# Toeplitz scratch written in sixteen parts, GpSimd's lo pass placed behind the next pairs, and a reordered beginning

## What was changed

Four things change. The write of `toeplitz_rows`, one transfer on SyncE's queue at step 3, becomes sixteen transfers on ScalarE's queue, one every four steps from step 12 on, each of 8 of the 128 copies of all 32 rows. In the mixing, GpSimd's lo pass of a group also waits until the next group's pairs are done, and VectorE forms pairs three groups ahead where it was two. In the beginning, GpSimd does the memsets of `v_lo`, `bias_rows` and the constant row of `qk_stacked` after its first power, once the first rows are normalised; ScalarE makes the high halves of the query and key weights and the biases ahead of its steps; VectorE makes the low halves at other steps (query and key weights at -20, biases at -17, value weights at -12 where all stood at -15). The second batch of x is loaded by a transfer of its own ahead of the rest.

```diff
--- before.py
+++ after.py
@@ -56,6 +56,7 @@
 FIRST_THIRDS = 2
 T_PAD = P + D
 T_WIDTH = 2 * T_PAD + 1
+ROW_PARTS = 16
 KS = P // 16
 W320 = THIRDS
 
@@ -230,7 +231,7 @@
             return bank(kind, b, i)[:].rearrange("p (c t) -> p c t", c=KC)
 
 
-        s_x = [sem("x_first_loaded"), sem("x_rest_loaded")]
+        s_x = [sem(f"x_loaded_{n}") for n in ("first", "second", "rest")]
         s_tab, s_small, s_bias = sem("tables_loaded"), sem("small_loaded"), sem("bias_loaded")
         s_wload = [sem(f"weight_loaded_{n}") for n in ("c", "qk", "v", "o")]
         s_pset = sem("constant_step")
@@ -283,8 +284,9 @@
                 sp.dma_start(wqk32, wd[:, 0:2 * D]).then_inc(s_wload[1], 16)
                 sp.dma_start(wv32, wd[:, 2 * D:3 * D]).then_inc(s_wload[2], 16)
                 sp.dma_start(wo32, wo.rearrange("(c p) n -> p c n", p=P)).then_inc(s_wload[3], 16)
+                sp.dma_start(X[:, TT:2 * TT], x_tiles[:, TT:2 * TT]).then_inc(s_x[1], 16)
                 sp.wait_ge(s_wload[2], 16)
-                sp.dma_start(X[:, TT:], x_tiles[:, TT:]).then_inc(s_x[1], 16)
+                sp.dma_start(X[:, 2 * TT:], x_tiles[:, 2 * TT:]).then_inc(s_x[2], 16)
                 sp.dma_start(k32, kpad).then_inc(s_k, 16)
 
                 def max_rows(n):
@@ -314,11 +316,6 @@
                     n = plan.quad(m, -12)
                     if n is not None:
                         stacks(n)
-                    if m == 3:
-                        sp.wait_ge(s_klo, 1)
-                        sp.dma_start(t_rows[:, :, 0:2 * T_PAD],
-                                     k_halves.rearrange("g h w -> g (h w)").unsqueeze(1).to_broadcast([XG, P, 2 * T_PAD])
-                                     ).then_inc(s_rows, 16)
                 sp.wait_ge(s_cT, 16 * KC)
 
             @block.gpsimd
@@ -328,11 +325,14 @@
                 pool.memset(half[:], -0.5)
                 pool.memset(nmax[:], 0.0)
                 pool.memset(v_hi[:], V_SCALE)
-                pool.memset(v_lo[:], 0.0)
                 written(pool.memset(units[:], C_SCALE))
-                written(pool.memset(bias_rows[2 * DH:, :], 0.0))
-                pool.memset(stack[3 * DH:3 * DH + 1, :, 1], MAX_SCALE).then_inc(s_const, 1)
-                pool.wait_ge(s_const, 1)
+
+                def rest_of_constants():
+                    pool.wait_ge(s_xn, TT)
+                    written(pool.memset(v_lo[:], 0.0))
+                    written(pool.memset(bias_rows[2 * DH:, :], 0.0))
+                    pool.memset(stack[3 * DH:3 * DH + 1, :, 1], MAX_SCALE).then_inc(s_const, 1)
+                    pool.wait_ge(s_const, 1)
 
                 def power(v_, out, waited, done, b):
                     pool.wait_ge(waited, b + 1)
@@ -352,6 +352,8 @@
                     b = plan.batch(m, -26)
                     if b is not None:
                         power(ve, rstd, s_var, s_rstd, b)
+                        if b == 0:
+                            rest_of_constants()
                     for b in plan.after(m, "wo", 1, 2):
                         power(ve2, rstd2, s_var2, s_rstd2, b)
                     for t in range(TT):
@@ -511,6 +513,14 @@
                     act.dma_start(ctxn[:, b % 2], ctx_in[b:b + 1].rearrange("a (t p) d -> p (a t) d", p=P)
                                   ).then_inc(s_ctxn[b % 2], 16)
 
+                def write_rows(n):
+                    if n == 0:
+                        act.wait_ge(s_klo, 1)
+                    of = slice(n * P // ROW_PARTS, (n + 1) * P // ROW_PARTS)
+                    act.dma_start(t_rows[:, of, 0:2 * T_PAD],
+                                  k_halves.rearrange("g h w -> g (h w)").unsqueeze(1).to_broadcast(
+                                      [XG, P // ROW_PARTS, 2 * T_PAD])).then_inc(s_rows, 16)
+
                 def halves_of_weights(job, dst, src, scale):
                     act.wait_ge(s_wload[job], 16)
                     nc.scalar.activation(dst[:], src, ACT.Copy, scale=scale).then_inc(s_whi, 1)
@@ -580,7 +590,7 @@
                     if b == 0 and t == 0:
                         act.wait_ge(s_wlo, W_O)
                     if b == B // 2 and t == 0:
-                        act.wait_ge(s_rows, 16)
+                        act.wait_ge(s_rows, 16 * ROW_PARTS)
                     nc.scalar.activation(vT[:, :, b, t * P:(t + 1) * P], chunks("vT", b, t), ACT.Copy,
                                          scale=KV_SCALE).then_inc(s_vT, 1)
 
@@ -588,10 +598,10 @@
                 load_ctx(0)
                 load_ctx(1)
                 halves_of_weights(0, wc_hi, wc32, WC_SCALE)
+                halves_of_weights(1, wqk_hi, wqk32, WD_SCALE)
+                bias_high()
                 for m in steps:
                     if m == -17:
-                        halves_of_weights(1, wqk_hi, wqk32, WD_SCALE)
-                        bias_high()
                         halves_of_weights(2, wv_hi, wv32, WD_SCALE)
                     if m == -2:
                         halves_of_weights(3, wo_hi, wo32, WO_SCALE)
@@ -615,6 +625,8 @@
                     for b in plan.after(m, "sk", TT - 1, 3):
                         if b + 2 < B:
                             load_ctx(b + 2)
+                    if m % 4 == 0 and 0 <= m // 4 - 3 < ROW_PARTS:
+                        write_rows(m // 4 - 3)
 
             @block.vector
             def _(dve):
@@ -643,7 +655,7 @@
                     nc.vector.tensor_scalar(ve_[:], mv_[:, :, 1], EPS, None, ALU.add).then_inc(done, 1)
 
                 def moments(b, t):
-                    if t == 0 and b < 2:
+                    if t == 0 and b < 3:
                         dve.wait_ge(s_x[b], 16)
                     return nc.vector.bn_stats(stats[:, t, :], tile_of(b, t))
 
@@ -782,11 +794,12 @@
                         half_of_weights(1, wc_lo, wc32, wc_hi, WC_SCALE)
                         dve.wait_ge(s_small, 32)
                         written(nc.vector.tensor_scalar(bc_sb[:], bc_sb[:], X_SCALE * WC_SCALE, None, ALU.mult))
-                    if m == -15:
                         half_of_weights(2, wqk_lo, wqk32, wqk_hi, WD_SCALE)
+                    if m == -17:
                         bias_low()
                         dve.wait_ge(s_tab, 16)
                         nc.vector.tensor_copy(ident_bf[:], ident)
+                    if m == -12:
                         half_of_weights(5, wv_lo, wv32, wv_hi, WD_SCALE)
                     if m == 0:
                         dve.wait_ge(s_khi, 1)
@@ -952,7 +965,7 @@
             with nc.Block() as block:
                 @block.sync
                 def _(sp):
-                    sp.wait_ge(s_rows, 16)
+                    sp.wait_ge(s_rows, 16 * ROW_PARTS)
                     for g in range(XG):
                         if g >= TR:
                             sp.wait_ge(s_y, (g - TR + 1) * KC)
@@ -994,6 +1007,7 @@
                 def _(pool):
                     for g in range(XG):
                         pool.wait_ge(s_kvhi, g + 1)
+                        pool.wait_ge(s_kv, min(g + 2, XG))
                         nc.gpsimd.tensor_tensor(kv_lo[:, g % KR], kv32[:, g % 2], kv_hi[:, g % KR],
                                                 ALU.subtract).then_inc(s_kvlo, 1)
 
@@ -1030,9 +1044,10 @@
 
                     pairs(0)
                     pairs(1)
+                    pairs(2)
                     for g in range(XG - 1):
-                        if g + 2 < XG:
-                            pairs(g + 2)
+                        if g + 3 < XG:
+                            pairs(g + 3)
                         if g:
                             sums(g - 1)
                         weigh(g)
```

## The program it belongs to

```python
x = x + attn(layernorm(x))       # C = xn @ W_c + b_c, rotary on the first 64 of 128 columns; q, k, v = split(C @ W_d + b_d)
                                 # 16 heads of 32, softmax(q k^T / sqrt(32)) v, then @ W_o + b_o
x = x + mix(layernorm(x), ctx)   # per group of 8 positions: kv[i, j] = v_i * ctx_j; y = causal convolution of kv with k
                                 # (by FFT) + kv * skip; out_j = sum_i y[i, j] * ctx_i
x = x + ffn(layernorm(x))        # weights of 4096 x 512 unpacked from 4-bit codes and scales; gelu(gate) * up, then down
```

## The kernel as it stood

| what | value |
|---|---|
| time, median of 3 runs | 1742.01 us (1735.13 to 1742.65) |
| profiled execution: time, span | 1740.31 us, 1738.4 us |
| TensorE (PE) busy | 1508.1 us, 87% of the span |
| VectorE (DVE) busy | 1255.2 us, 72% |
| ScalarE (ACT) busy | 577.5 us, 33% |
| GpSimd (POOL) busy | 329.6 us, 19% |
| stretch 80 to 100 us | every engine busy 0.00 us, DMA share 0.97 |
| stretch 200 to 300 us (attention) | PE 86.81, DVE 93.20 us busy, DMA share 0.39 |
| stretch 540 to 600 us (mixing) | PE 48.57, DVE 60.00, POOL 30.81 us busy |
| feed-forward | from about 745 us to the end |

### Profiler output for the unedited kernel

How to read it: one execution, slowest core, us unless ns; L and a number is a source line. 1 busy time by engine, 2 the same in 40 slices (tenths; PEclk the granted TensorE clock), 3 DMA queues, 4 the chain that set the end, 5 groups by cost and what they waited for, 6 DMA issues and landing times.

```text
span 1738.4 us, 22782 instructions
## 1 busy us (share of the span) xinstructions
PE 1508.1 (87%) x8624; PEld 747.6 (43%) x8624; DVE 1255.2 (72%) x1785; ACT 577.5 (33%) x896; POOL 329.6 (19%) x209
## 2 busy tenths in 40 slices
PE   3237888867888876788999999999999999999998
PEld 2225666543333334343444444444444444444443
DVE  4338999857999999866758568478477487586544
ACT  2336777742222221333223223232233233232221
POOL 2225666654544541000000000000000000000000
PEclk9768999997999997899999999999999999999999
DMA  6773443304111110201101002002011011000001
GB/s 226 175 179 111 120 141 104 105 22 109 32 35 31 31 31 1 73 0 37 37 1 48 26 1 71 4 11 62 0 35 39 2 37 37 1 1 1 25 25 49
DMA packets 59976, 90.16 MB, mean 52 GB/s; under 512 B 4660, under 2 KB 37940, under 8 KB 59352
## 3 DMA queue, kind: packets, MB, share of 16 engines
q1 hardware_dynamic: 56816, 80.25, 16.3%
q10 hardware_dynamic: 3048, 8.41, 1.5%
HBM read 61.31 MB, written 27.26 MB: 51 GB/s over the span
## 4 chain that ended last, share of the span: by engine, by line
PE 53%; DVE 5%; ACT 1%; issue 0%; DVEq 0%; ACTq 0%
PE ff_p_gate L1267 18%; PE ff_p_down L1283 17%; PE ff_p_up L1267 17%; DVE ff_w_lo L1166 1%; DVE ff_hidden L1394 0%; DVE ff_gated L1391 0%; DVE weights L854 0%; DVE ctx_transposed L1370 0%; DVE ff_tanh_arg L1386 0%; DVE ff_hidden_lo L1399 0%; ACT ff_hidden_hi L1340 0%; ACT ff_tanh L1337 0%; DVE sign_bits L843 0%; DVE ff_stats L882 0%; DVE ff_cubic L1385 0%
## 5 line engine op out<-in xcount | busy, mean ns | idle before, releaser
L1267 PE MATMUL ff_p_gate<-ctx_transposed,norm_t 128*128 128x512 f16 x1024 | 308.8, 383 | 9.0 <-DVE ff_w_lo L1166 5.4
L1267 PE MATMUL ff_p_up<-ctx_transposed,norm_t 128*128 128x512 f16 x1024 | 305.1, 380 | 0.2 <-DVE ff_hidden L1394 0.2
L979 PE MATMUL p_conv<-pairs_hi,toeplitz_halves 128*128 128x512 f16 x640 | 197.0, 382 | 54.3 <-issue 42.0
L1283 PE MATMUL ff_p_down<-norm_t,ff_hidden_hi 128*128 128x512 f16 x512 | 194.7, 380 | 3.2 <-DVE residual L1364 3.0
L1267 PE MATMUL ff_p_gate<-ctx_transposed,ff_w_lo 128*128 128x512 f16 x512 | 196.4, 384 | 0.0
L1283 PE MATMUL ff_p_down<-ff_w_lo,ff_hidden_hi 128*128 128x512 f16 x512 | 194.8, 380 | 0.0
L1283 PE MATMUL ff_p_down<-norm_t,ff_hidden_lo 128*128 128x512 f16 x512 | 194.7, 380 | 0.0
L1267 PE MATMUL ff_p_up<-ctx_transposed,ff_w_lo 128*128 128x512 f16 x512 | 194.0, 379 | 0.0
L1332 ACT ACTIVATE ff_cubic<-ff_p_gate 128x512 f32<-128x512 f32 x128 | 76.3, 596 | 349.0 <-PE ff_p_gate L1267 349.0
L1385 DVE TENSOR_SCALAR ff_cubic<-ff_cubic 128x512 f32<-128x512 f32 x128 | 54.5, 426 | 184.8 <-ACT ff_cubic L1332 184.3
L343 POOL TENSOR_TENSOR p_lo<-p,p_hi 128x512 f16<-128x512 f32 x128 | 152.9, 1199 | 164.2 <-ACT p_hi L572 163.8
(11 more groups left out here) (145 smaller groups left out, 2480.7 us busy)
## 6 DMA issues: line engine op xcount, KB each, us to landing
qk_rows<-qk SPq DMA_DIRECT2D x96, 128.0 KB, 2.0
qk_stacked<-qk_rows SPq DMA_DIRECT2D x64, 192.0 KB, 2.7
codes<-packed SPq DMA_DIRECT2D x16, 768.0 KB
code_scales<-scales SPq DMA_DIRECT2D x16, 768.0 KB
toeplitz_rows<-norm_t SPq DMA_DIRECT2D x1, 10240.0 KB, 54.2
toeplitz_halves<-toeplitz_rows SPq DMA_DIRECT2D x32, 256.0 KB, 3.1
ctx_natural<-ctx_natural_in ACTq DMA_DIRECT2D x8, 512.0 KB, 3.7
ctx_transposed<-ctx_t ACTq DMA_DIRECT2D x4, 1024.0 KB, 6.4
```

The lines of the kernel that those rows point to most:

```text
L979: last = nc.tensor.matmul(pY[r][:, c * PAIRS:(c + 1) * PAIRS], toe[:, g % TR, half, cols], v_[:, g % KR, pairs_of], start=(n == 0), stop=( ...
L1267: last = nc.tensor.matmul(bank[:], w[:, r, hc // 2, third, e, cols], x_[:, q, e, tokens], start=(m == 0), stop=(m == 11))
L1283: last = nc.tensor.matmul(pD[t][:], h_[:, k % 2, tile], w[:, r, hc // 2, 2, hc % 2, :], start=(hc == 0 and m == 0), stop=(hc == HC - 1 and ...
```

## On the chip

New time over old: 0.9453, so faster.

The changed kernel takes 1645.38 us (median of 4 runs, 1642.19 to 1649.86); the kernel before takes 1742.33 us (median of its 4 runs). The ratio of the mean times is 0.9453, 95% interval 0.9418 to 0.9487: 5.5% faster.

A forecast was written before the change was run, and what follows sets the result against it. It took TensorE to bound the untouched feed-forward and VectorE to set the mixing's period, with one standstill in attention; savings of 42 + 7 + 44 = 93 us from 1742 gave 1649 us, 8 times in 10 between 1630 and 1682.

The forecast's parts named there:

- The sum: Whole kernel: 42 us from attention, 7 from the beginning and 44 from the mixing, 93 us off 1742, giving 1649 us.
- the pairs hardly advance: Mixing: VectorE's pairs take 3.86 us because they make little progress while GpSimd's lo pass runs.
- 4.07 us of lo fit beside sums and weighing: Mixing: GpSimd's lo pass, moved behind the next pairs, fits beside about 4.5 us of VectorE's other work; period about 6.8 us.
- Strongest way to a slower kernel: Mixing: the lo pass holds up the sums, 10.8 us per group, about 1771 us; slower by over 0.5% given 0.04.
- behind the 10 MB of Toeplitz rows in the same queue: Attention: the small transfer of a quad's row maxima waits 50.1 us there, and nothing else can run meanwhile.
- that wait goes: Attention: writing the rows in sixteen parts on ScalarE's queue, one every four heads, removes the 50.1 us stall.
- The term of 42 us: Attention: net gain of about 42 us from removing the 50.1 us stall, after giving back an estimated 8 us.
- The 8 us given back: Attention: estimated cost of moving the same bytes beside the heads' stacking transfers and of ScalarE issuing them.
- the 50.1 us of the one wait: Attention: the single standstill before the change, while a quad's row of maxima waits for its small transfer.
- Beginning: 7 us, and all after it: Beginning: the first query and key product, at 26.83 us before, starts about 7 us earlier, and everything behind it too.

## Afterwards

### Why the prediction was right

**The main cause of the measured outcome** is two waits of about equal worth that the change takes away. In the mixing, VectorE's pairs no longer run beside GpSimd's lo pass: they take 2.28 us instead of 3.86 in each of 32 groups, and the mixing 228.9 us instead of 273.7. Taking GpSimd's wait out again alone brought the pairs back to 3.85 us and the kernel to 1697.84 us. In the attention, the 10 MB of Toeplitz rows, once one transfer and now sixteen parts on another queue, no longer stop the heads for 50 us: the heads take 282.6 us instead of 322.2. With the old beginning put back, so that the attention differed from the kernel before by the rows alone, they took 283.4 us; with the rows put back into one transfer, still on ScalarE's queue, the kernel took 1673.50 us. The rest, 7.0 us, is the beginning.

**The sum.** The prediction was 1649 us from three terms, 42 us in the attention, 7 in the beginning and 44 in the mixing. The traces show 39.6, 7.0 and 44.8, and the median is 1645.38. The traces account for 90.3 us, the medians are 97 us apart: the traced execution of the changed kernel was the slowest of its four, and no trace places the difference.

**Mixing: "the pairs hardly advance" beside the lo pass, and 4.07 us of lo fit beside sums and weighing.** Both held: the pairs took 2.28 us alone, and lo (4.08 us), sums (2.27) and weighing (2.34) were unchanged beside each other. The period was forecast as about 6.8 us and is 6.66. The Trainium skill states, in "SBUF — State Buffer", section "SBUF: two separate sides", that VectorE operations with two operands in SBUF and a GpSimd operation that reads SBUF share a pair of ports under an exclusive lock, and that the one that starts second is blocked outright. The traces agree, to within 0.13 us: in the kernel before, the pairs, which read both operands from SBUF, took the 1.71 us that lo still had to run and then 2.15 us, where alone they take 2.28; the sums (one operand) and the weighing (one of two operands in PSUM) were not slowed by lo. What the prediction did not see is that moving the lo pass back is not enough by itself: with the lo pass moved but the pairs formed only two groups ahead, the convolution started late in every other group, the mixing took 247.0 us, 18.1 of the 44.8 us were missing, and the kernel took 1666.13 us. Three groups ahead without moving the lo pass gained nothing (274.0 us).

**Strongest way to a slower kernel: lo holds up the sums as it held up the pairs.** It did not; the sums stayed at 2.27 us with lo beside them, so the 1771 us forecast for that case stayed far off.

**Attention: the maxima wait "behind the 10 MB of Toeplitz rows in the same queue", and in parts on another queue "that wait goes".** The wait did go (the longest is now 3.9 us), but this step had its cause only in part. In the kernel before, the row of maxima was ready at 61.24 us and was issued only at 111.42 us; TensorE went on at 113.84. So it did not stand in the queue behind the rows: SyncE, which issues in the order of its program, was held up ahead of it, first in issuing a later quad's operand writes behind the rows (38.73 us; the lines stand in the last section), then until 110.59 us for these to land. No run issues the maxima ahead of these writes, so what that alone would give is open. And the shared queue is the smaller part. With the rows in one transfer on ScalarE's queue the small transfers still took 10.9 us instead of 2.0 to land, and the attention 306.7 us, 15.5 less than before; with the sixteen parts in SyncE's queue it took 292.6 us, 29.6 less, and the kernel 1656.65. The term of 42 us fits all the same, because the change did both at once. The Trainium skill states in "DMA: Bandwidth & Descriptors", section "Issuing engines are not separate DMA queues", that transfers issued by different engines end up on the same 16 DMA engines and interleave. The trace agrees: beside the one transfer on ScalarE's queue the DMA share was 1.00, and the small transfers of SyncE's queue were slow to land.

**The 8 us given back.** Heads 12 to 83, beside which the parts are written, took 171.0 us against 161.6 for the same heads before: 9.4 us back. Where it goes is in part argued: the stacking transfers land in a median of 4.7 us in the stretch from 66 to 125 us, where their median over the kernel before is 2.7, and beside heads 12 to 83 TensorE's waits for the row of maxima add up to 12.6 us instead of 5.2. The three other kernels with the same rows took 170.7 to 175.7 us for these heads, so the 8 us were too small by 1 to 6. The stall itself gave 48.4 us, less than the 50.1 us of the one wait: the quad of heads 4 to 7 took 7.3 us instead of 55.7.

**Beginning: 7 us, and all after it.** The first query and key product came 7.5 us earlier, the first head 7.0 us. With the old beginning put back alone, heads started 6.9 us later, the mixing 8.1 us later, and the span was 8.1 us longer: the pipeline behind does not take the lead back.

### What to carry to other kernels

Where a transfer of many megabytes runs beside small ones that a pipeline waits for, try to cut it and spread it over the steps first; giving it another queue helps too, but here it recovered about half of what cutting did (15.5 us against 29.6). Look also at what the issuing engine's program does between the data being ready and its transfer being issued: the wait can lie there. When two engines' instructions overlap, compare the duration of each with its duration alone or with a sibling of the same size: an instruction of the bounding engine that got longer by nearly the length of the overlap (here 1.58 of 1.71 us) is likely blocked, and a run without the overlap settles it. Ordering the other engine's work to fall beside other instructions cost those nothing here. When such an order delays an operand, give its consumer one more group of lead, else a part of the gain turns into a new wait.

### What the runs showed that I had not expected

With the rows written in one transfer on ScalarE's queue, small transfers in another queue took about three to five times as long (7.7 us against 2.7, 10.9 against 2.0), while the large one took 55.5 us against 54.2 in the kernel before: nearly all of the slowing fell on the small ones.

The issue of transfers was held up as well. In the kernel before, SyncE's next three transfers behind the rows took 38.73 us to issue, where three of the same size take about 1.43 us elsewhere in it. The next row of maxima, written by ScalarE at 60.97 us, is issued behind them:

```profile
55.25 0.67 SPq L319 DMA_DIRECT2D toeplitz_rows<-norm_t  x1
59.00 38.73 SPq L302 DMA_DIRECT2D qk_rows<-qk  x3
110.59 0.79 SPq L306 DMA_DIRECT2D qk_stacked<-qk_rows  x2
111.42 0.69 SPq L293 DMA_DIRECT2D qk_stacked<-minus_max_rows  x1
```

```profile
60.97 0.27 ACT L560 ACTIVATE minus_max_rows<-p_scores 8x128 f16<-8x128 bf16 x1 [0.44 <-PE p_scores L427]
```

With the rows in one transfer on ScalarE's queue, SyncE's groups of three took 4.95 and 6.71 us to issue. So a large transfer can cost the engine that issues behind it, not only those that wait for data.
